# One load for the decoder weights instead of two, and three small loads put on another queue

## The chip, the cores and the metric

The kernel runs on one core of a Trainium2 chip. The metric is the device time of one execution in microseconds (us). Each version is run several times, and the median counts.

## The reference, cut to what matters

The input `x` is 128 sequences of 32 tokens of width 128 (4096 tokens). Two layers follow one another. The first makes a weight of its own for each sequence from a condition vector, and feeds a mixture of eight experts:

```python
U = (mu @ W_dec + b_dec).reshape(B, IN_DIM + 1, K)     # mu: 128 x 64, W_dec: 64 x 3870, K = 30
param = jnp.einsum('bik,kj->bij', U, V)                # one 129 x 128 matrix for each sequence
out = x @ param[:, :-1, :] + param[:, -1, :]
# gate: top 2 of 8 experts, softmax; each expert: gelu(out @ W1.T + b1) @ W2.T + b2
x = x + sum of the two chosen experts, weighted
```

The second layer normalises and conditions `x` in six ways, mixes them, and runs a ternary feed-forward net of hidden width 512 over the result; it is added to `x`. Only the start of the first layer, the product `mu @ W_dec`, is touched here: nothing else can begin before `U` is there, since tokens are first multiplied by `U` (30 numbers for each input channel) and `V` is folded into the experts' first weights.

## The kernel before, in words

The tokens are taken in eight blocks of 512. For each block TensorE runs the experts (`H_`, `O_`, lines 633 and 645), the mixing and the net (`F`, line 729), and the order of the steps on each engine is written out by hand in `ORDER`. Ahead of all this stands a prologue that is not tiled over tokens:

- SyncE (the queue called SP, from line 414) issues most loads. It begins with the condition `mu`, laid out as 64 x 128 and loaded twice, into the upper and the lower 64 partitions of `muT` (line 420). Then come two loads of the decoder weights into the tile `Wd`, 128 partitions x 1920 numbers (line 422): columns 0 to 1919 of the 64 rows of `W_dec` go to partitions 0 to 63, columns 1920 to 3839 to partitions 64 to 127. After them: the first block of `x` (`keep`), `W1T`, small constants, `states`, `earlyB`, the rest of `x`, `W2`, `w3s`.
- ScalarE (the queue called ACT, from line 1071) issues five loads at its start: `wd_u` (the last 30 columns of `W_dec`, 64 x 30, a view of the tile `gap`), the bias `bdec`, `Vk`, `keepP`, `earlyP`. A wait for the first memsets (`setup0`) and a small table-loading activation follow, and then the load of the bias's last row (`bdec_u`, 30 numbers).
- VectorE and ScalarE wait until semaphore `ld_wd` stands at 64 (lines 1393 and 1082), that is, for four loads at 16 each, and then turn `Wd` into `Wp` (a view of the tile `hs`) piece by piece (lines 1398 and 1399 on VectorE, 1087 and 1088 on ScalarE). GpSimd has zeroed the other halves of `Wp` (line 1479).
- TensorE runs some warming matmuls on a tile of ones (line 816), then 30 products `Wp[k] x muT` (line 831). VectorE and ScalarE add the bias and put them into `Uall` (lines 1408 and 1094). At k = 28 TensorE also waits for `wd_u` (line 824, semaphore `ld_wu`) and multiplies it by `mu` (line 825).
- With `Uall` complete, `tm` (line 543) multiplies the first block of tokens, and everything else follows.

Tokens times `U` are later split into a high and a low part; VectorE's step `tcl` (line 1367) makes the low part for blocks 3 to 7 (the words `tcl3` to `tcl7` in its order), GpSimd's step of the same name for blocks 0 to 2.

Of the kernel before, what the change touches and what calls it, by code (L numbers as in the profile page):

```python
# [37 lines left out]
def build(nc, A, out):  # L38
    B, S = A["cond_512T"].shape[1], 32
    TOK = A["xT"].shape[1]  # L40
    D = P
# [4 lines left out]
    MU, KR = A["cond_512T"].shape[0], A["V"].shape[0]  # L46
# [15 lines left out]
    with ExitStack() as ctx:  # L62
        def sb(name, shape, dt=F32, stack=ctx):
            return stack.enter_context(nc.sbuf_tensor(name, shape, dt))
# [12 lines left out]
        def sems(*names):  # L77
            return [ctx.enter_context(nc.semaphore(n)) for n in names]
# [40 lines left out]
        DH = D // 2  # L119
        Wd = sb("Wd", [P, KR * DH], stack=early)  # L120
# [4 lines left out]
        wd_u = gap[0:MU, KA + KR:KA + 2 * KR]  # L125
# [16 lines left out]
        muT = sb("muT", [P, B], stack=early)  # L142
# [79 lines left out]
        CT = nc.dram_tensor("ctm", [A["ctg"].shape[0] * A["msg"].shape[0], 3 * P], F32, kind="Internal").ap()  # L222

        ld_v, ld_wd, ld_wu, ld_bd, ld_small, ld_W1T, ld_const, ld_state = sems("ld_v", "ld_wd", "ld_wu", "ld_bd", "ld_small", "ld_W1T", "ld_const", "ld_state")
        ld_x = sems("ld_x0", "ld_x1")
        ld_w = sems(*[f"ld_w{i}" for i in range(4)])
        ld_w2 = sems("ld_experts")[0]
# [5 lines left out]
        ts_stored = sems("ts_stored0", "ts_stored1")  # L234
# [180 lines left out]
        def _(sp):  # L415
            def load(dst, src, s):
                sp.dma_start(dst, src).then_inc(s, 16)

            for at in (0, MU):
                load(muT[at:at + MU, :], A["cond_512T"], ld_wd)  # L420
            for h in range(2):
                load(Wd[h * MU:(h + 1) * MU, :], A["W_dec"][:, h * KR * DH:(h + 1) * KR * DH], ld_wd)
            load(keep[0][:, :], A["xT"][:, 0:T], x_in[0])
            load(W1T[:, :], A["W1T"], ld_W1T)
            sp.wait_ge(setup0, 1)
# [116 lines left out]
        def _(pe):  # L542
# [275 lines left out]
            for k in range(KR):  # L818
                if k % 4 == 0:
                    who = PIECES[k // 4]  # L820
                    pe.wait_ge(wd_dve if who == "v" else wd_act, PIECES[:k // 4 + 1].count(who))
                if k == 28:
                    pe.wait_ge(vt_ready, 1)
                    pe.wait_ge(ld_wu, 16)
                    pe.matmul(bank[7][0:KR, 256:256 + B], wd_u, muT[0:MU, :], start=True, stop=True)
                    pe.wait_ge(ld_small, 16)
                    pe.matmul(bank[7][0:KA, 384:384 + E], VT3, wgf, start=True, stop=True)
                if k == 20:
                    pe.wait_ge(ld_v, 32)
                    pe.transpose(bank[7][:, 384:384 + KR], Vk[:, :], ident[0:KR, 0:KR]).then_inc(vt_mm, 1)  # L830
                mm = pe.matmul(bank[k // 4][:, (k % 4) * B:(k % 4 + 1) * B], Wp[:, k, :], muT[:, :], start=True, stop=True)  # L831
                if k % 4 == 3 or k == KR - 1:
                    mm.then_inc(u_mm, 1)
            branch = [n for n, (_, words) in enumerate(ORDER["PE"]) if "br" in words.split()][0] + 1
            run(steps, ORDER["PE"][:branch])
            pe.wait_ge(low_flag, 1)
# [9 lines left out]
        def _(act):  # L846
# [224 lines left out]
            def load(dst, src, s):  # L1071
                act.dma_start(dst, src).then_inc(s, 16)

            load(wd_u, A["W_dec"][:, KR * D:KR * (D + 1)], ld_wu)
            load(bdec, A["b_dec"][:, 0:KR * D].rearrange("o (i k) -> (o i) k", k=KR), ld_bd)
            load(Vk[:, :], A["V"], ld_v)
            load(keepP[:, :], A["keepP"], ld_v)
# [23 lines left out]
        def _(dve):  # L1101
# [265 lines left out]
            def tcl(b):  # L1367

                dve.wait_ge(tc_hi, b + 1)
                if b >= 3:  # L1370
                    dve.wait_ge(ts_stored[b % 2], 16 * ((b - 1) // 2))
                dve.wait_ge(tc_lo, b)
                dve.tensor_tensor(tsS[b % 2][32:64, :], tT[b % 2][:, :], tsS[b % 2][0:32, :].bitcast(F32), ALU.subtract).then_inc(tc_lo, 1)

# [2 lines left out]
                     "flr": partial(fl_tail, TAIL["r"]), "flp": partial(fl_tail, TAIL["p"]),  # L1377
                     "for": partial(fo_tail, TAIL["r"]), "fop": partial(fo_tail, TAIL["p"]), "al": lambda i, n: al(n), "am": lambda i: s_m(),
                     "wl": lambda i, n: wl(n), "lm": lambda i: low_sum(), "tcl": lambda i, b: tcl(b), "la": lambda i: low_any(),
                     "tb": lambda i, b: tb(b), "gxl": lambda i, g: gxl(g), "bl": lambda i: b2l(), "gl": lambda i: g96l(), "top": lambda i, g: top(g), "gww": lambda i, g: gww(g),  # L1380
                     "sv": lambda i, n: (s_z, s_a, s_w, s_n, s_y, s_f, s_mix)[n](), "sml": lambda i, n: sml(n)}
# [168 lines left out]
```

## Time and profile before

| | |
|---|---|
| median of 3 runs | 434.95 us (434.4 to 435.2) |
| the profiled execution | 435.2 us, of which the span from first to last instruction is 433.4 us |
| mean granted TensorE clock | 0.982 of full |
| TensorE, VectorE, ScalarE, GpSimd busy | 95%, 73%, 67%, 28% of the span |
| moved by DMA | 45.06 MB |

The span is the time from the first to the last instruction; the execution is 1.8 us longer. Busy shares are averages over the whole span. They say little about the prologue, where TensorE waits for loads, so that stretch is read by itself: the chain that ended last, the issues of the two queues, and what the DMA engines moved.

### The profile page before, as it was taken

The page shows a single profiled execution, that of the slowest core. Times are in us where ns is not written, and L with a number is a line of the kernel's source. Part 1 is how long each engine was busy: PE and PEld are TensorE (multiplying, and loading weights), DVE is VectorE, ACT ScalarE, POOL GpSimd, SP SyncE. Part 2 cuts the span into 40 slices and gives each one's busy share as a digit, 9 for nine tenths or more (in the row PEclk, how much of TensorE's full clock was granted, in tenths as well). Part 3 has the DMA queues.
Part 4 walks back from the last instruction along what each step waited for, and adds up shares of the span by engine and source line. Part 5 has one row for each costly group of instructions (what it writes and reads, how often), then busy time and mean ns, then how long its engine had stood idle before and what let it go on. Part 6 is the DMA issues. An engine that isn't in the chain of part 4 may idle for free.

```text
span 433.4 us, 5747 instructions
## 1 busy us (share of the span) xinstructions
PE 413.8 (95%) x1804; PEld 271.8 (63%) x1804; DVE 314.5 (73%) x655; ACT 291.9 (67%) x518; POOL 119.3 (28%) x124
## 2 busy tenths in 40 slices
PE   5988999999999999999999999999999999898996
PEld 2855546544557765776666764776577556667774
DVE  4799699887996487667867666678864788666653
ACT  2577866895765876667736785686668374857654
POOL 3036401255336520235143000447035031110000
PEclk9897799999999999999999999999999999999998
DMA  7976545653444433314622260325502210000000
GB/s 204 381 330 212 138 98 155 159 188 102 118 125 113 110 112 82 106 31 124 165 52 77 48 171 0 88 60 156 181 0 65 73 56 0 2 0 24 2 24 26
DMA packets 30040, 45.06 MB, mean 104 GB/s; under 512 B 3541, under 2 KB 22458, under 8 KB 29498
## 3 DMA queue, kind: packets, MB, share of 16 engines
q1 hardware_dynamic: 25680, 32.88, 26.9%
q0 software_dynamic: 3584, 10.49, 7.3%
q10 hardware_dynamic: 746, 1.32, 1.0%
q8 instruction: 15, 0.25, 0.2%
q14 instruction: 15, 0.12, 0.1%
HBM read 40.67 MB, written 4.03 MB: 103 GB/s over the span
## 4 chain that ended last, share of the span: by engine, by line
PE 81%; DVE 10%; DMA 3%; issue 3%; ACT 3%; POOL 1%; SPq 0%; DVEq 0%; ACTq 0%
PE bank L753 21%; PE bank L651 21%; PE bank L789 7%; PE bank L699 7%; PE bank L643 6%; PE bank L738 5%; PE bank L667 2%; PE bank L831 2%; PE bank L706 2%; DMA Wd<-W_dec_in 2%; PE bank L778 1%; DMA gwbs<-gate_w 1%; PE bank L558 1%; PE bank L712 1%; PE bank L631 1%
## 5 line engine op out<-in xcount | busy, mean ns | idle before, releaser
L651 PE MATMUL bank<-mG,W 128*128 128x512 f32 x256 | 121.4, 600 | 0.2 <-DVE mG L1188 0.2
L898 ACT ACTIVATE mG<-bank,keepP 128x512 f32<-128x512 f32 x128 | 85.2, 686 | 29.1 <-PE bank L643 19.1
L1461 POOL TENSOR_TENSOR rstd<-ve,mhalf 128x4 f32<-128x4 f32 x24 | 32.4, 1352 | 205.3 <-DVE ve L1203 205.2
L1188 DVE TENSOR_TENSOR mG<-mG,gwbs 128x1024 f32<-128x1024 f32 x64 | 77.3, 1218 | 2.0 <-DMA gwbs<-gate_w 0.7
L651 PEld LDWEIGHTS bank<-mG,W 128*128 128x128 f32 x256 | 48.0, 192 | 40.0 <-issue 35.6
L643 PE MATMUL bank<-ts,A 96*128 96x512 f32 x128 | 64.2, 544 | 1.8 <-ACT mG L898 1.1
L963 ACT ACTIVATE G<-bank,keepP 128x512 f32<-128x512 f32 x48 | 32.2, 691 | 27.9 <-PE bank L753 27.6
L1442 POOL DMA_INDIRECT gp<-pgb_in,ixall x32 | 35.8, 1118 | 27.1 <-issue 9.2
L753 PE MATMUL bank<-hB_h,h2w_h 128*128 128x512 f32 x96 | 39.8, 414 | 0.0
L1445 POOL DMA_INDIRECT gcm<-ctm,ixcm x32 | 36.4, 1136 | 9.8 <-issue 9.4
L753 PE MATMUL bank<-hA_h,h1w_h 128*128 128x512 f32 x96 | 38.7, 403 | 0.0
L753 PE MATMUL bank<-hB_l,h2w_h 128*128 128x512 f32 x96 | 37.7, 393 | 0.0
L753 PE MATMUL bank<-hA_l,h1w_h 128*128 128x512 f32 x96 | 37.6, 392 | 0.0
L643 PEld LDWEIGHTS bank<-ts,A 96*128 96x128 f32 x128 | 24.3, 195 | 20.2 <-issue 11.3
L1273 DVE TENSOR_TENSOR hC_l<-G,hC_h 128x1024 fp32r<-128x1024 f32 x12 | 14.7, 1224 | 29.0 <-ACT hC_h L988 26.0
L955 ACT ACTIVATE G<-bank,hs 128x512 f32<-128x512 f32 x24 | 16.5, 686 | 12.9 <-PE bank L738 12.8
L1260 DVE SCALAR_TENSOR_TENSOR G<-G,bank 128x512 f32<-128x512 f32 x24 | 16.4, 684 | 9.2 <-ACT G L955 8.8
L753 PEld LDWEIGHTS bank<-hA_h,h1w_h 128*128 128x128 f32 x96 | 18.1, 188 | 5.1 <-issue 1.4
L753 PEld LDWEIGHTS bank<-hB_h,h2w_h 128*128 128x128 f32 x96 | 18.1, 188 | 5.0 <-issue 1.4
L753 PEld LDWEIGHTS bank<-hB_l,h2w_h 128*128 128x128 f32 x96 | 18.1, 188 | 4.7 <-issue 1.0
L738 PE MATMUL bank<-fin_h,w_h 128*128 128x512 f32 x48 | 20.8, 432 | 0.0
L1273 DVE TENSOR_TENSOR hB_l<-G,hB_h 128x1024 fp32r<-128x1024 f32 x12 | 14.5, 1222 | 8.4 <-ACT hB_h L988 8.2
(242 smaller groups left out, 782.0 us busy)
## 6 DMA issues: line engine op xcount, KB each, us to landing
gwbs<-gate_w SPq DMA_DIRECT2D x32, 512.0 KB
keep<-xT_in SPq DMA_DIRECT2D x8, 256.0 KB, 6.2
outT<-keep SPq DMA_DIRECT2D x8, 256.0 KB, 2.0
t_split<-tsS SPq DMA_DIRECT2D x7, 192.0 KB
ts<-t_split SPq DMA_DIRECT2D x7, 192.0 KB
W1T<-W1T_in SPq DMA_DIRECT2D x1, 1024.0 KB, 10.4
W<-W2T_in SPq DMA_DIRECT2D x1, 1024.0 KB, 12.7
hs<-h1T_in SPq DMA_DIRECT2D x1, 1024.0 KB, 8.5
```

The costliest lines, as they stand in the source:

```text
L643: pe.matmul(HM[n % 2][:, :], A96[:, c * P:(c + 1) * P], ts[b % 2][:, :], start=True, stop=True).then_inc(h_mm, 1)
L651: mm = pe.matmul(OACC[:, :], W2[:, e * HC + c, :], mG[n % NMG][:, c, :], start=False, stop=(e == E - 1 and c == HC - 1))
L699: mm = pe.matmul(XL[:, :], wmix[:, m, :], src[:, :], start=False, stop=(m == 3))
L738: mm = pe.matmul(FB[use % 3][:, :], w12[a][:, w_, k * P:(k + 1) * P], fin[x_][:, :], start=(n == 0), stop=(n == end))
L753: mm = pe.matmul(FB[use % 3][:, :], w[a][:, kc, c * P:(c + 1) * P], src[x_][:, kc, :], start=(kc == 0 and n == 0), stop=(kc == FC - 1 and ...
L789: mm = pe.matmul(tail_bank(j, FC + k), w[a][:, kc, c * P:(c + 1) * P], src[x_][:, kc, j.cols], start=(kc == 0 and n == 0), stop=(kc == FC ...
L898: act.activation(mG[e % NMG][:, c % HC, :], HM[n % 2][:, :], ACT.Gelu, bias=b1c[:, c:c + 1]).then_inc(m_gelu, 1)
L963: act.activation(G[:, k % FC, :], FB[(b * USES + FC + k) % 3][:, :], ACT.Gelu, scale=fsc[:, k + FC:k + FC + 1])\
L1188: dve.tensor_tensor(mine, mine, gate.unsqueeze(1).broadcast_to([P, HC, TT, P]), ALU.mult).then_inc(m_q, 1)
L1442: pool.indirect_dma_start(out=gp[b % 2][:, t, :], out_offset=None, in_=A["pgb"], in_offset=bass.IndirectOffsetOnAxis(ap=ixall[:, 0, j:j + ...
L1445: pool.indirect_dma_start(out=gcm[b % 2][:, t, :], out_offset=None, in_=CT, in_offset=bass.IndirectOffsetOnAxis(ap=ixcm[:, j:j + 1].bitcas ...
L1461: step(pool.tensor_tensor(rstd[:, n, :], ve[:, n, :], mhalf[:, :], ALU.pow))
```

## The change

The two loads of `Wd` become one load whose source is a pattern of three dimensions: 2 halves, 64 rows, 1920 columns. Its destination is the whole tile, 128 partitions. The two loads of `muT` are issued by ScalarE, ahead of its own five, and `wd_u` now raises `ld_wd` too, which therefore again ends at 64 (one load of `Wd`, two of `muT`, one of `wd_u`); the semaphore `ld_wu` and TensorE's wait for it go. In VectorE's `tcl` a condition is dropped from a wait.

```diff
-            for at in (0, MU):
-                load(muT[at:at + MU, :], A["cond_512T"], ld_wd)
-            for h in range(2):
-                load(Wd[h * MU:(h + 1) * MU, :], A["W_dec"][:, h * KR * DH:(h + 1) * KR * DH], ld_wd)
+            load(Wd[:, :], A["W_dec"][:, 0:KR * D].rearrange("m (h c) -> h m c", h=2), ld_wd)
             load(keep[0][:, :], A["xT"][:, 0:T], x_in[0])
...
                     pe.wait_ge(vt_ready, 1)
-                    pe.wait_ge(ld_wu, 16)
                     pe.matmul(bank[7][0:KR, 256:256 + B], wd_u, muT[0:MU, :], start=True, stop=True)
...
-            load(wd_u, A["W_dec"][:, KR * D:KR * (D + 1)], ld_wu)
+            for at in (0, MU):
+                load(muT[at:at + MU, :], A["cond_512T"], ld_wd)
+            load(wd_u, A["W_dec"][:, KR * D:KR * (D + 1)], ld_wd)
...
                 dve.wait_ge(tc_hi, b + 1)
-                if b >= 3:
-                    dve.wait_ge(ts_stored[b % 2], 16 * ((b - 1) // 2))
+                dve.wait_ge(ts_stored[b % 2], 16 * ((b - 1) // 2))
```

## Rows read from the trace of the kernel before

**Rows 1.** The page: span, busy time and share of each engine.

```profile
span 433.4 us, 5747 instructions
...
PE 413.8 (95%) x1804; PEld 271.8 (63%) x1804; DVE 314.5 (73%) x655; ACT 291.9 (67%) x518; POOL 119.3 (28%) x124
```

**Rows 2.** The chain that ended last, 0 to 64 us: start, length, what.

```profile
1.97 0.60 SPq L417
2.61 6.53 DMA Wd<-W_dec_in
9.17 0.39 DVE hs L1398
...
10.12 6.33 PE bank L831 x40
...
16.62 1.98 PE bank L831 x16
...
19.78 0.74 ACT Uall L1094 x2
```

**Rows 3.** Timeline, 0 to 24 us: start, length, engine, line, operation, count.

```profile
0.73 1.21 SPq L417 DMA_DIRECT2D muT<-cond_512T_in  x2
...
1.97 1.24 SPq L417 DMA_DIRECT2D Wd<-W_dec_in  x2
...
3.51 0.48 ACTq L1072 DMA_DIRECT2D earlyP<-earlyP_in  x1
...
10.12 6.33 PE L831 MATMUL bank<-muT,hs 128*128 128x128 f32 x40 [3.94 <-DVE hs L1399]
...
14.69 1.93 DVE L1408 TENSOR_TENSOR Uall<-bank,gap 128x512 f32<-128x512 f32 x2 [1.35 <-DMA gap<-b_dec_in]
...
20.66 1.12 PE L558 MATMUL bank<-keep,Uall 128*30 128x32 f32 x32 [0.91 <-ACT Uall L1094]
```

**Rows 4.** DMA issues, 0 to 60 us: count, size of each, us to landing.

```profile
W1T<-W1T_in SPq DMA_DIRECT2D x1, 1024.0 KB, 10.4
...
Wd<-W_dec_in SPq DMA_DIRECT2D x2, 480.0 KB, 5.7
...
earlyP<-earlyP_in ACTq DMA_DIRECT2D x1, 657.5 KB, 10.6
...
keepP<-keepP_in ACTq DMA_DIRECT2D x1, 83.0 KB, 6.2
muT<-cond_512T_in SPq DMA_DIRECT2D x2, 32.0 KB, 2.2
...
gap<-b_dec_in ACTq DMA_DIRECT2D x1, 0.1 KB, 10.5
```

**Rows 5.** DMA from 398 to 403 us, one store of 128 rows: packets by size, issue.

```profile
DMA packets 145, 0.28 MB, mean 56 GB/s; under 512 B 16, under 2 KB 16, under 8 KB 144
...
outT<-keep SPq DMA_DIRECT2D x1, 256.0 KB, 2.0
```

**Rows 6.** DMA from 106.2 to 109.3 us, seven loads of few rows.

```profile
DMA packets 152, 0.08 MB, mean 26 GB/s; under 512 B 40, under 2 KB 136, under 8 KB 152
...
OG<-gate_parts SPq DMA_DIRECT2D x3, 16.0 KB
idx<-ic_row_in SPq DMA_DIRECT2D x2, 10.0 KB
idx<-im_row_in SPq DMA_DIRECT2D x2, 6.0 KB
```

**Rows 7.** Stretches: PE, PEld, DVE, ACT, POOL busy, PEclk, DMA share, GB/s.

```profile
2.00:9.00 7.00, 4.17 (x8) 1.56 (x6) 2.20 (x6) 1.54 (x2) 2.10 (x2) 1.00 0.88 199
9.00:13.00 4.00, 2.88 (x18) 2.91 (x19) 3.64 (x10) 3.62 (x6) 0.00 (x0) 0.78 1.04 433
...
10.12:16.45 6.33, 6.33 (x41) 6.21 (x41) 4.83 (x10) 4.51 (x13) 0.00 (x0) 0.73 1.03 357
16.55:19.72 3.17, 3.17 (x25) 2.68 (x24) 2.45 (x6) 1.60 (x6) 0.00 (x0) 1.00 1.04 413
```

More of the change, by code:

```diff
@@ L222, in build @@
         CT = nc.dram_tensor("ctm", [A["ctg"].shape[0] * A["msg"].shape[0], 3 * P], F32, kind="Internal").ap()
-        ld_v, ld_wd, ld_wu, ld_bd, ld_small, ld_W1T, ld_const, ld_state = sems("ld_v", "ld_wd", "ld_wu", "ld_bd", "ld_small", "ld_W1T", "ld_const", "ld_state")
+        ld_v, ld_wd, ld_bd, ld_small, ld_W1T, ld_const, ld_state = sems("ld_v", "ld_wd", "ld_bd", "ld_small", "ld_W1T", "ld_const", "ld_state")
         ld_x = sems("ld_x0", "ld_x1")
```

## The prediction

> **What bounds the kernel now.** I read the page first: TensorE is busy for 95% of the span [rows 1], so the body of the kernel is TensorE's and the change leaves it alone. What the change touches lies ahead of the body, so the second view is the chain that ended last, in order of time, over the first microseconds [rows 2]. Its first long piece is the load of `Wd`: the second half is issued at 2.61 and lands at 2.61 + 6.53 = 9.14 us. Then two turning copies, then TensorE's products at 10.12, which run on without a gap worth naming until 19.7, then ScalarE's last piece of `Uall` at 19.78, and the first tokens at 20.66 [rows 3]. Between 9.14 and 20.66 everything is a consequence of the landing: a microsecond on the landing is a microsecond on the end. The third view is the issues of the two queues with their landing times [rows 3, 4], the fourth the packets of single transfers [rows 5, 6], and the last the rates in stretches [rows 7].
>
> **What the change does to the landing of `Wd`.** The new load is the first on SP. It begins at 0.73 instead of 1.97 and 2.61, since `muT`'s two issues (1.21 us together) are gone from in front [rows 3]. Taken alone that is a gain of 1.2 us or more. What decides is on how many DMA engines it runs.
>
> The marks in the trace tell how many engines a transfer used. A store of 128 rows of 2 KB shows 16 marks under 512 B beside its 128 data packets (144 under 8 KB) [rows 5]: sixteen engines. Between 106.2 and 109.3 us seven small loads land [rows 6]. By the kernel, `idx<-ic_row` has 5 rows and `idx<-im_row` has 3 (two of each), and each of the three loads of `OG` is a pattern of 8 x 4 x 128, 32 rows of 512 B. Data packets of under 2 KB are 136 - 40 = 96, which is 3 x 32; larger ones are 152 - 136 = 16, which is 2 x (5 + 3). Marks are 40, which is 2 x 5 + 2 x 3 + 3 x 8. So `OG` with its 32 rows ran on 8 engines, not 16: what counted was the size of the outermost dimension of the pattern, 8, and not the number of rows. At sixteen engines each the seven would have left 112 marks.
>
> The new source pattern has 2 as its outermost dimension (`h`, 64 rows within each half, in strides that can't be merged: 1920 columns within rows of 3870). Its destination counts 128. No row shows a transfer whose two sides differ so; by the reading above, the number of engines must divide both, which leaves 2. This agrees with the Trainium skill, page "DMA: Bandwidth & Descriptors", section "Why a DMA increments its semaphore by 16 and not by 1": the engines of a copy are the largest number up to 16 that divides the slowest dimension of both patterns. By that rule the sum is the one below; by one 128-partition load on all engines it would be the first rival's.
>
> The sum, then, for two engines:
> - Bytes: 2 x 480 KB [rows 4] over 2 engines is 491,520 B for each.
> - The pace of one engine: 433 GB/s at a share of 1.04 is 26.0 GB/s for a busy engine [rows 7], and 491,520 / 26,000 = 18.9 us. By 433 / 16 = 27.1 GB/s it would be 18.1. I take 18.5, as the stretch also holds small packets, which lower its mean.
> - The other queue shares these two engines meanwhile: `muT` 64, `keepP` 83, `earlyP` 657 KB [rows 4] and about 38 KB in `wd_u`, `bdec` and `Vk` (by the kernel's shapes) are 842 KB, a sixteenth of them 53.9 kB, at 26 GB/s 2.1 us. Between 0 (served after) and 4 (small packets cost more than their bytes); 2.0 taken.
> - What a transfer costs beyond its bytes: `muT` of 32 KB lands 2.2 us after its issue [rows 4], nearly all of it fixed; 2.1.
> - Landing: 0.73 + 2.1 + 18.5 + 2.0 = 23.3 us. Before it was 9.14, so +14.2 us.
>
> The old `Wd` was slower than its bytes asked: 199 GB/s at a share of 0.88 between 2 and 9 us is 14.1 GB/s for a busy engine [rows 7]. Both old loads wrote only 64 of the 128 partitions with sixteen engines at once, and the next stretch, of loads over all partitions, ran at 26. I read this as sixteen writers on half the partitions. Two writers with a half each shouldn't meet it; if they do, see the third rival.
>
> **What follows the landing.** TensorE's products start 1 us after it, as now. Their clock: from 10.12 to 16.45 the mean granted clock was 0.73, part of it at the lower level of 1.2 GHz, after TensorE had been idle for 3.94 us, from 6.2 [rows 3]; from 16.55 to 19.72 it was 1.00, at 2.4 GHz [rows 7]. Twenty products took 6.33 us, and eight took 1.98 at full clock [rows 2], so twenty would take 5.0 and the dip cost 1.3 us. Afterwards TensorE is idle from 6.2 to about 24 and starts at the lower level rather than falling to it later. That costs between nothing and a second dip of 1.3; 0.4 taken. The stall for the last bias row (1.35 us on VectorE up to 14.69 [rows 3]) goes, as that row is there long before 24. It is worth nothing: TensorE never waited for it, and the copies catch up before TensorE's last products.
>
> Total +14.2 + 0.4 = +14.6 us on the profiled execution (435.2, of it 433.4 span): 449.8. The median was 0.25 lower, so 449.5.
>
> **The rest of the change.**
> - The loads behind `Wd` on SP queue up on its two engines. `keep`, `W1T` and all others up to `w3s` are about 5.1 MB by the kernel's shapes, 0.32 MB for each engine, 12.3 us at 26 GB/s. They are in by about 36, `keep` and `W1T` first (80 KB an engine, 3.1 us, so by 26.5). Their first use, now at 20.66 and 21.7, comes at about 35. Without this cover they would add up to those 3.1 us. The other fourteen engines are done earlier.
> - ScalarE issues two loads more, 1.2 us by SP's price for the same [rows 3]. Behind them stand `wd_u`, `bdec`, `Vk`, `keepP`, `earlyP` (3.51 becomes 4.7) and ScalarE's table-loading activation. All are hidden by the wait until 23. `w12s`, issued after ScalarE's turning, moves with the landing; it is used tens of microseconds later.
> - `ld_wd` now also waits for `wd_u`, and VectorE's and ScalarE's turning stand behind it. It is 7.5 KB behind `muT`, in long before 23. TensorE's dropped wait at k = 28 was passed at once. Nothing.
> - VectorE's `tcl` runs for blocks 3 to 7 alone, so the condition was always true: the same instructions. Nothing.
>
> **The rivals.**
> 1. Faster: the load runs on sixteen engines, eight rows each. Speaking for it: the destination has 128 partitions, and no row shows an outer dimension of 2 against 128. Against it: `OG`'s 8 marks for 32 rows [rows 6]. Then 983 KB at 433 GB/s take 2.3 us, and with 2.1 fixed and the small packets between it lands at about 5.4. Products start at 6.4. They take 9.6 less the dip's 1.3, to 14.7. But the last bias row, 10.5 us behind its issue now [rows 4], is behind `earlyP` and holds VectorE's four pieces of 1 us until about 10.5, so `Uall` is complete at about 15.5 to 16 instead of 20.5: -4.5 us, 430.5. The Trainium skill speaks for this one as well: "DMA: Bandwidth & Descriptors", section "Rules for kernel authors", advises one 128-partition transfer in place of two to disjoint halves; the trace has no such transfer of `Wd`.
> 2. No change: sixteen engines, but `muT` and `wd_u`, now in small packets that alternate with the large ones, end the wait as late as `Wd` did, at about 9. For it: `keepP`, 83 KB behind smaller loads on that queue, took 6.2 us to land [rows 4]. Against it: `muT` is first there. 435.
> 3. Much slower: two engines at the pace of the old load, 14.1 GB/s: 491,520 B take 34.9 us, the landing is at 39.7, +30.5 and the clock: 466. For it: no row shows a long transfer on two engines. Against it: the stretch after `Wd` at 26.
>
> **How the numbers follow.** My forecast 0.87, rival one 0.08, rival two 0.02, rival three 0.03. The forecast's own range: the engine's pace (18.1 to 18.9), the other queue (0 to 4) and the clock (0 to 1.3) give +11.8 to +17.9, 446.7 to 452.8; with loads that queue behind added, up to 455. 445.5 to 455 leaves out the rivals and little of the forecast, under 2 in 10. Within 0.2% (0.9 us) is what a measurement can't tell from no change: 0.02; faster 0.08; slower 0.90.
>
> **What would show it.** `Wd` should be one issue of 960 KB, first on SP, landing 21 to 24 us after its issue. VectorE's first turning copy should stand at about 23 and wait for this load, the first tokens at about 35. Between 8 and 20 us the DMA share should be near 2 of 16 engines once the other loads are through. From the first tokens on, the chain should be as before, 14 to 15 us later. If the first copy comes before 9 us, the reading of the marks was wrong and rival one holds. If it comes near 40, rival three does.

## The result, and the profile after

The changed kernel takes 455.48 us, the median of 4 runs (453.87 to 456.99), beside 434.67 us for the kernel before (4 runs, 432.74 to 435.2). The ratio is 1.0487, with a 95% interval of 1.0435 to 1.0539. So the change costs 20.8 us. The forecast was slower by 14.6 us, at 449.5, with a range of 445.5 to 455.0: the direction held, and the time is 0.5 us above the range.

The page of the changed kernel, with the lines that answer to [rows 1], the line of the granted clock (40 equal slices of the span, in tenths of full speed) and the packets, megabytes and share of `q1`. That is SP's own queue: the packets of `muT` left it when ScalarE took them over, as the first experiment shows.

```profile
span 454.7 us, 5746 instructions
...
PE 414.7 (91%) x1804; PEld 272.5 (60%) x1804; DVE 314.6 (69%) x655; ACT 292.0 (64%) x518; POOL 118.5 (26%) x124
...
PEclk9559969999999999999999999999999999999998
...
q1 hardware_dynamic: 25490, 32.82, 25.9%
```

The engines do the same work as before: TensorE is busy for 414.7 us against 413.8, VectorE for 314.6 against 314.5. Only the span grew, by 21.3 us. The profiled execution took 456.51 us. Nearly all of the new time is idle. The line of the clock shows where: in slices two and three of 40 (11 to 34 us) the granted clock is about half, and TensorE has nothing to do there until 30.91.

The chain that ended last, from the start to 45 us (start, length, what); it answers to [rows 2]:

```profile
0.74 0.56 ACTq L1068
1.32 0.61 ACTq L1068
1.96 27.98 DMA gap<-W_dec_in
29.97 0.39 DVE hs L1395
...
30.91 6.94 PE bank L827 x40
38.03 1.98 PE bank L827 x16
...
41.19 0.74 ACT Uall L1092 x2
```

The first turning copy starts at 29.97 instead of 9.17, 20.8 us later. The chain names `wd_u` (a view of `gap`), but `Wd`, `muT` and `wd_u` raise one semaphore, and the trace can't say which of them came last. The experiment with the large load alone tells it below.

The timeline of the same execution (start, length, engine, line, operation, count, and in brackets the idle time before it with what ended it); it answers to [rows 3]:

```profile
0.72 0.75 SPq L417 DMA_DIRECT2D Wd<-W_dec_in  x1
...
2.76 3.97 SPq L417 DMA_DIRECT2D G<-keepB_in  x3
...
8.43 4.11 SPq L417 DMA_DIRECT2D iota<-iota_in  x2
...
14.52 4.76 SPq L417 DMA_DIRECT2D b2f<-b_in  x3
...
29.84 0.46 SPq L417 DMA_DIRECT2D w3s<-w3T_in  x1
...
30.91 6.94 PE L827 MATMUL bank<-muT,hs 128*128 128x128 f32 x40 [24.50 <-DVE hs L1396]
...
42.07 1.12 PE L555 MATMUL bank<-keep,Uall 128*30 128x32 f32 x32 [0.91 <-ACT Uall L1092]
```

The first tokens start at 42.07 instead of 20.66: +21.4 us, of which 20.8 is the landing and 0.6 the clock (6.94 us for the products instead of 6.33). The span grew by as much as the first tokens moved, so nothing was lost or given back after them. New, and not forecast, are SP's own issues: three small loads took 3.97 us, two took 4.11, three took 4.76, where they took 0.95, 0.66 and 0.95 in the kernel before. The last load of the prologue leaves at 29.84 instead of 13.36.

Stretches of the same execution, as in [rows 7] (busy time of PE, PEld, DVE, ACT, POOL, then the granted clock, the busy share of the 16 DMA engines and GB/s):

```profile
2.00:6.00 4.00, 4.00 (x7) 1.57 (x6) 2.20 (x6) 1.17 (x1) 2.10 (x2) 1.00 0.83 261
6.00:10.00 4.00, 0.41 (x2) 0.01 (x1) 0.00 (x0) 0.37 (x2) 0.00 (x0) 1.00 1.04 242
...
14.00:18.00 4.00, 0.00 (x0) 0.00 (x0) 0.00 (x0) 0.00 (x0) 0.00 (x0) 0.50 0.14 53
...
22.00:26.00 4.00, 0.00 (x0) 0.00 (x0) 0.00 (x0) 0.00 (x0) 0.00 (x0) 0.50 0.54 155
```

From 14 to 18 us a share of 0.14 is 2.2 engines, and they move 53 GB/s: two engines at about 26, alone. Ahead of that stretch all engines are busy with `keep`, `W1T` and `earlyP` as well, but at a low pace: 242 GB/s at a share of 1.04, where the kernel before moved 433 GB/s at the same share [rows 7]. From about 20 us on there is a second wave, which the forecast had not foreseen.

### The profile page after: what moved, and what is told of

It reads as the page before. It is cut to its first block, busy times and chain, and to the rows that moved or that the text cites. A ratio compares the mean times of both kernels' runs of the same rounds, so it can differ in the third digit from the quotient of the medians.

```text
span 454.7 us, 5746 instructions
## 1 busy us (share of the span) xinstructions
PE 414.7 (91%) x1804; PEld 272.5 (60%) x1804; DVE 314.6 (69%) x655; ACT 292.0 (64%) x518; POOL 118.5 (26%) x124
## 3 DMA queue, kind: packets, MB, share of 16 engines
q1 hardware_dynamic: 25490, 32.82, 25.9%
## 4 chain that ended last, share of the span: by engine, by line
PE 78%; DVE 8%; DMA 7%; ACT 3%; issue 2%; POOL 1%; ACTq 0%; DVEq 0%
PE bank L648 21%; PE bank L750 20%; PE bank L786 6%; PE bank L696 6%; PE bank L640 6%; DMA gap<-W_dec_in 6%; PE bank L735 5%; PE bank L664 2%; PE bank L827 2%; PE bank L703 2%; PE bank L775 1%; DMA gwbs<-gate_w 1%; ACT mG L894 1%; PE bank L628 1%; PE bank L709 1%
## 5 line engine op out<-in xcount | busy, mean ns | idle before, releaser
L750 PE MATMUL bank<-hB_h,h2w_h 128*128 128x512 f32 x96 | 39.7, 414 | 0.0
L827 PE MATMUL bank<-muT,hs 128*128 128x128 f32 x60 | 9.7, 332 | 24.5 <-DVE hs L1396 24.5
L951 ACT ACTIVATE G<-bank,hs 128x512 f32<-128x512 f32 x24 | 16.5, 687 | 12.9 <-PE bank L735 12.9
L827 PEld LDWEIGHTS bank<-muT,hs 128*128 128x128 f32 x60 | 9.2, 244 | 24.9 <-issue 24.9
```

The costliest lines, as they stand in the source:

```text
L750: mm = pe.matmul(FB[use % 3][:, :], w[a][:, kc, c * P:(c + 1) * P], src[x_][:, kc, :], start=(kc == 0 and n == 0), stop=(kc == FC - 1 and ...
```

## The experiments

All times are in us. Each ratio is against the kernel before, run beside it on the same chip. The ratios stand as recorded: they aren't simply the quotients of the two medians named, and differ from these by up to 0.34%. Eight of the experiments take a copy of `W_dec` (`W_rows`, `W_cut`) or of `mu` (`mu_rows`) that is laid out in another order ahead of the launch; the numbers and their count are the same.

### The two halves back, the rest of the change kept

```diff
-            load(Wd[:, :], A["W_dec"][:, 0:KR * D].rearrange("m (h c) -> h m c", h=2), ld_wd)
+            for h in range(2):
+                load(Wd[h * MU:(h + 1) * MU, :], A["W_dec"][:, h * KR * DH:(h + 1) * KR * DH], ld_wd)
```

with both waits on `ld_wd` at 80.

> The changed kernel with its one load of Wd split again into the two loads of 64 rows; muT and wd_u stay on ScalarE's queue and on the same semaphore. Theory (the outermost dimension of 2 confines the one load to two DMA engines): the landing is back at 8 to 9 us, TensorE's products start at 9 to 10 us, and the time is 433.5 us, 1.2 under the kernel before, since muT is no longer in front on SP. Rival (moving muT and wd_u to ScalarE's queue is what delays the wait): the first turning copy stays near 30 us and the time near 455 us.

Measured: 434.96 (10 runs) beside 435.67 (19 runs); the ratio is 0.9998 (0.9969 to 1.0028). The packets of SP's queue in the kernel before and in this one, and the issues up to 75 us with their landing times:

```profile
q1 hardware_dynamic: 25680, 32.88, 26.9%
```

```profile
q1 hardware_dynamic: 25520, 32.82, 26.8%
```

```profile
Wd<-W_dec_in SPq DMA_DIRECT2D x2, 480.0 KB, 5.8
...
muT<-cond_512T_in ACTq DMA_DIRECT2D x2, 32.0 KB, 5.9
...
gap<-W_dec_in ACTq DMA_DIRECT2D x1, 7.5 KB, 7.6
```

All of the loss is in the single load. The packets give its engines. From 25680 to 25520 are the two loads of `muT`, 2 x (64 rows + 16 marks), which went to ScalarE's queue. With two loads of `Wd`, of 16 marks each, there are 25520 packets, with the one load 25490. The data packets are the same 128 rows, so the one load leaves 32 - 30 = 2 marks. It ran on two engines.

The gain that was expected from `Wd`'s earlier start didn't come. `Wd` was in at about 7 us, but the first copy stood at 9.84: `wd_u`, 7.5 KB, issued at 2.25, took 7.6 to land. It now holds the semaphore that it didn't raise before. `muT` took 5.9 instead of the 2.2 of [rows 4]. Both are small packets on the other queue, and it is their start that is late: in this trace those of `muT`, 0.05 us long, start 1.8 to 5.4 us after the first packet of `Wd`.

### The single load alone, in the kernel before

```diff
-            for h in range(2):
-                load(Wd[h * MU:(h + 1) * MU, :], A["W_dec"][:, h * KR * DH:(h + 1) * KR * DH], ld_wd)
+            load(Wd[:, :], A["W_dec"][:, 0:KR * D].rearrange("m (h c) -> h m c", h=2), ld_wd)
```

with both waits on `ld_wd` at 48.

> The kernel before with the one load of Wd alone; muT stays on SP in front of it, wd_u on its own semaphore. Theory of the two engines: the first turning copy at 30 to 31 us and 454 to 457 us, the whole loss of the change. Rival (the moved loads): 435 us.

Measured: 456.52 (4 runs), ratio 1.0481 (1.042 to 1.0543). The chain:

```profile
1.98 28.85 DMA Wd<-W_dec_in
30.85 0.39 DVE hs L1397
```

This is the whole of the loss, +20.9 beside the changed kernel's +20.8, and here the wait bears the name of `Wd`: `muT` is issued ahead of it on the same queue, and `wd_u` raises a semaphore of its own and landed 2.4 us after its issue. Moving `muT` and `wd_u` made nothing worse under the cover of the long load.

### The same load from an array of 128 rows

```diff
-            load(Wd[:, :], A["W_dec"][:, 0:KR * D].rearrange("m (h c) -> h m c", h=2), ld_wd)
+            load(Wd[:, :], A["W_rows"], ld_wd)
```

> The changed kernel with the same one load, but from an array of 128 rows of 1920 columns that the host lays out (the two halves under each other), so that both sides of the transfer have 128 as their outermost dimension. Theory of the two engines: 16 engines, landing at 5 to 6 us, products at 6 to 7 us, and, with the bias row landing at about 10.5 us and holding VectorE, a time of 430 to 431 us, under the kernel before by 4. Rival (one load of 960 KB at the head of the queue is itself what hurts, whatever its pattern): first copy near 30 us, 455 us.

Measured: 436.28 (10 runs), ratio 1.0022 (0.9996 to 1.0048). A line of the page, the issues and two lines of the timeline:

```profile
q1 hardware_dynamic: 25504, 32.82, 27.1%
```

```profile
Wd<-W_rows_in SPq DMA_DIRECT2D x1, 960.0 KB, 4.8
...
gap<-W_dec_in ACTq DMA_DIRECT2D x1, 7.5 KB, 7.8
```

```profile
9.83 0.39 DVE L1395 COPY hs<-Wd 64x256 f32<-64x256 f32 x1 [5.59 <-DMA gap<-W_dec_in]
...
12.49 0.53 SPq L417 DMA_DIRECT2D w3s<-w3T_in  x1
```

The destination, bytes, count of rows and count of instructions are those of the changed kernel. The source's outermost dimension is 128 instead of 2, and its rows lie one behind the other instead of 15,480 B apart. Marks are 14 more (25504 - 25490), so 16 engines, and the time from issue to landing falls from about 29 us to 4.8. The distance of the rows isn't the cause: in the next experiment two engines read the old array at 27 GB/s each. The time expected was missed, for the same reason as above: `wd_u` landed at 9.8 and took `Wd`'s place. SP's last load left at 12.49, so its long issues came with the two-engine load.

### The neighbours held back until the load is in

```diff
+            sp.wait_ge(ld_wd, 64)        # SP, between Wd and keep
...
-            load(earlyP[:, :], A["earlyP"], ld_small)
...
             act.wait_ge(ld_wd, 64)
+            load(earlyP[:, :], A["earlyP"], ld_small)
```

> The changed kernel, but SP waits for ld_wd before it issues keep, W1T and all that follows, and ScalarE issues earlyP after the same wait: while Wd comes in on its two engines, the other fourteen have next to nothing to move. It asks why the landing was 29.9 us and not the 23.3 us forecast. Theory A (the packets of the two engines, 291 ns when alone, are slowed to 400 to 600 ns while the other engines write to the same memory): landing at 22 to 22.5 us, products at 23 us, a time of 447 to 449 us. Theory B (two engines need this long for this source by themselves, whatever the others do): landing stays at 28 to 30 us, 455 us or more, as the other loads come later too.

Measured: 449.06 (4 runs), ratio 1.0326 (1.026 to 1.0392). The chain and a stretch:

```profile
1.96 20.55 DMA gap<-W_dec_in
22.53 0.39 DVE hs L1396
```

```profile
14.00:18.00 4.00, 0.00 (x0) 0.00 (x0) 0.00 (x0) 0.00 (x0) 0.00 (x0) 0.50 0.13 55
```

The load lands at 22.5 instead of 29.9. With both halves written by one engine each, the pace is 55 GB/s, 27 for each of two engines, where the sum had used 26.6 (491,520 B in 18.5 us). So the pace of the load itself was forecast right, and 7.4 us come from the other loads.

### Only the later loads held back

```diff
             load(keep[0][:, :], A["xT"][:, 0:T], x_in[0])
             load(W1T[:, :], A["W1T"], ld_W1T)
             sp.wait_ge(setup0, 1)
+            sp.wait_ge(ld_wd, 64)
```

> The changed kernel, with SP waiting for ld_wd before the small constants, states, earlyB and the rest of x; keep, W1T and earlyP still come in beside Wd. It tells which neighbours slow the two engines. If the bursts after 19 us (states, earlyB, keep, x) carry part of the delay as the packet times of the changed kernel suggest, the landing is at 26.5 to 28 us, between the 22.5 of the quiet kernel and the 29.9 of the change. If only W1T, keep and earlyP matter, it stays at 29 to 30 us; if only the later loads matter, it is at 22.5 to 23 us.

Measured: 452.93, a single run (435.3 before, 12 runs). The chain:

```profile
1.96 24.65 DMA gap<-W_dec_in
26.64 0.39 DVE hs L1396
```

The landing falls from 29.9 to 26.6, so the small constants, `states`, `earlyB` and the rest of `x` are worth 3.3 of the 7.4; `keep`, `W1T` and `earlyP`, which run beside `Wd` from the start, are worth the other 4.1 (26.6 - 22.5).

The packets of `Wd` in the three traces tell how. With the others held back nearly all of the 64 on an engine take 0.29 us each, and the mean is 0.305. With `keep`, `W1T` and `earlyP` beside them the mean is 0.342, and in the changed kernel 0.372, with many packets at up to 0.6 us while the others run. For 64 packets that is 19.5, 21.9 and 23.8 us; from the first packet to the last they need 19.8, 23.8 and 26.6. So of 6.8 us more, 4.3 are packets of the load that last longer, and 2.5 are gaps between them. In eight of the gaps on each engine, 0.195 us long, one of `earlyP`'s eight packets runs: 1.6 us.

### More engines: patterns with an outermost dimension of 4 and 8

```diff
-            load(Wd[:, :], A["W_dec"][:, 0:KR * D].rearrange("m (h c) -> h m c", h=2), ld_wd)
+            load(Wd[:, :], A["W_cut"].rearrange("m (h c) -> h m c", h=4), ld_wd)   # 4 x 32 x 1920; or h=8: 8 x 16 x 1920
```

> The changed kernel with the same numbers of Wd laid out by the host as 32 rows of four pieces, loaded by one transfer whose pattern is 4 x 32 x 1920 instead of 2 x 64 x 1920. Theory (the size of the outermost dimension is the number of engines): each of four engines has 32 packets; at the 0.41 us a packet that the change's 26.6 us for 64 show, and 3.3 us around them, the landing is at 15 to 17 us and the time 440 to 443 us. Rival (any three-dimensional source pattern in strides is slow): landing at 30, 455 us.

> The same with 8 x 16 x 1920. Theory: 16 packets for each of eight engines, Wd landing at 9 to 11 us, first copy at 9.8 to 11 us (wd_u lands at about 9.8 in any case), time 435 to 437 us. Rival: landing at 30, 455 us; or, if only an outer dimension of 2 is bad, both this and the one with 4 at e3's 9.8 us and 436 us.

Measured: with 4 the time is 452.45 (4 runs), ratio 1.0381 (1.0333 to 1.0428), with 8 it is 441.34 (4 runs), ratio 1.0125 (1.0081 to 1.0169). The first copy stands at 26.37 and 16.44. The line of the page and of the chain, for the one and for the other:

```profile
q1 hardware_dynamic: 25492, 32.82, 27.5%
...
26.37 0.39 DVE hs L1395
```

```profile
q1 hardware_dynamic: 25496, 32.82, 27.2%
...
16.44 0.39 DVE hs L1395
```

The marks follow the outermost dimension exactly: 25490, 25492, 25496 and 25504 for 2, 4, 8 and 128 are 25488 plus 2, 4, 8 and 16 engines. Both times missed what was expected by some 10 and 5 us. Twice the engines took off only 3.6 us of the landing (29.97 to 26.37), where half the bytes for each should have taken off 9.

### The same two with the neighbours held back

The line of the last diff and the three of the quiet experiment together.

> e10_outer4 (pattern 4 x 32 x 1920) with the other loads held back as in e4_quiet, so that the four engines are alone. In e10 the four engines took until 26.4 us, hardly less than the two engines' 29.9. Theory P (engines that write partitions 32 apart at the same moment share one way into the memory, so four engines move no more than two): share of the DMA engines 4 of 16, 0.25, but still 50 to 55 GB/s, and the landing at 21 to 23 us, as with two engines alone. Theory N (the neighbours' loads alone slowed the four engines): 100 to 108 GB/s and the landing at 12 to 14 us.

> e11_outer8 (pattern 8 x 16 x 1920) with the other loads held back in the same way. Theory P: eight engines, 16 partitions apart, share four ways: a share of 0.5, 100 to 110 GB/s, landing at 12 to 14 us. Theory N: 200 to 215 GB/s and the landing at 7.5 to 9 us.

Measured: a single run each, 446.01 and 438.22 (435.09 before). The first copy stands at 19.22 and 12.34. A stretch and a line of the chain of the one with 4, and of the one with 8:

```profile
10.00:14.00 4.00, 0.00 (x0) 0.00 (x0) 0.00 (x0) 0.00 (x0) 0.00 (x0) 0.65 0.25 66
...
19.22 0.39 DVE hs L1396
```

```profile
6.00:10.00 4.00, 1.41 (x4) 0.49 (x2) 0.00 (x0) 0.00 (x0) 0.00 (x0) 1.00 0.52 134
...
12.34 0.39 DVE hs L1396
```

Alone, four engines move 66 GB/s and eight 134, not 104 and 208. A share of 0.25 is four busy engines at 16.5 GB/s each, one of 0.52 is 8.3 busy engines at 16.1, where the two of the changed kernel have 27. The slowness of four and eight is therefore in the load itself and not only in its neighbours. Both came nearer to theory P than to N, though faster than P had it (66 for 50 to 55, 134 for 100 to 110). The pattern suggests a cause. If each engine takes one index of the outermost dimension, then with 4 the engines begin at partitions 0, 32, 64 and 96, with 8 at every sixteenth, with 2 at 0 and 64: the pace is low where engines write partitions 32 apart at the same moment, and full where the two are 64 apart.

The packets fit it: alone on two engines they take 0.29 us, and with four and eight most lie between 0.29 and about twice that. A rival is the source, since the rows of `W_cut` lie 30,720 and 61,440 B apart. Rows that lie apart don't slow sixteen engines as such: the 128 rows of 6,144 B of `xTr`, 16,384 B apart, took 0.234 us each in the kernel before, 26 GB/s. But these very distances were not tried with another destination, so the runs don't exclude it. The Trainium skill, page "SBUF — State Buffer", section "Door 1: The DMA port swizzle (why `[64,N]` ≈ `[32,N]`)", has a mechanism that fits: partitions 32 apart go through one port, and those 64 apart through two. By that rule four engines share two ports and eight share four; the measured 66 and 134 are 33 for each such port, above the 27 that one engine moved. That the pairs meet at a port is argued from the page and not shown by a run.

### What the sixteen-engine load can bring

Three steps from the kernel with `W_rows`, each on the one before. First, `wd_u` is taken off the shared semaphore:

```diff
-            load(wd_u, A["W_dec"][:, KR * D:KR * (D + 1)], ld_wd)
+            load(wd_u, A["W_dec"][:, KR * D:KR * (D + 1)], ld_wu)      # PE waits for ld_wu again; waits on ld_wd at 48
```

> The kernel with the 128-row load of Wd, and wd_u back on a semaphore of its own with TensorE's wait at k = 28. In e3_rows128 Wd landed at 5.5 us, but the first turning copy stood at 9.8, when wd_u landed. Theory (wd_u, 7.5 KB behind muT on ScalarE's queue, is now the last of the four loads and takes the place of Wd): the first copy at 6.6 to 7.3 us, held by muT, products from about 8 us; as the last bias row still lands at about 15 and holds the copies of U, the time is only 0.3 to 1.0 us under the kernel before, 434 to 435. Rival (the turning waits for something else, such as Wd itself): first copy at 9.8 us, time unchanged.

Measured: 434.36 (6 runs) beside 435.3 (12 runs), ratio 0.9956 (0.9916 to 0.9997). The timeline:

```profile
7.94 0.39 DVE L1396 COPY hs<-Wd 64x256 f32<-64x256 f32 x1 [3.70 <-DMA muT<-cond_512T_in]
...
15.31 1.87 DVE L1406 TENSOR_TENSOR Uall<-bank,gap 128x512 f32<-128x512 f32 x2 [3.21 <-DMA gap<-b_dec_in]
```

The wait moved twice. The first copy is at 7.94 and waits for `muT`, and what it gained is then held up on VectorE, 3.21 us, by the bias's last row (0.1 KB, issued last on ACT's queue). This profiled execution was the slowest of the six, 438.34. Next, that row is loaded ahead of `Vk`, `keepP` and `earlyP`:

```diff
             load(bdec, A["b_dec"][:, 0:KR * D].rearrange("o (i k) -> (o i) k", k=KR), ld_bd)
+            load(bdec_u, A["b_dec"][:, KR * D:KR * (D + 1)].rearrange("o k -> k o"), ld_bd)
...
-            load(bdec_u, A["b_dec"][:, KR * D:KR * (D + 1)].rearrange("o k -> k o"), ld_bd)
```

> e7_rows128_own with the load of the last bias row issued ahead of Vk, keepP and earlyP on ScalarE's queue. Theory (the bias row is the next bound): it lands at 9 to 10 us, TensorE runs through from 8 us, the first tokens are at 17 to 18.5 us instead of 20.7, time 432 to 433 us against 435 before. Rival (loads of x and W1T or the clock take the place): no more than 0.5 us under e7.

Measured: 433.63 (7 runs), ratio 0.9931 (0.9899 to 0.9964). The timeline:

```profile
8.10 0.39 DVE L1396 COPY hs<-Wd 64x256 f32<-64x256 f32 x1 [3.86 <-DMA muT<-cond_512T_in]
12.29 1.04 DVE L1406 TENSOR_TENSOR Uall<-bank,gap 128x512 f32<-128x512 f32 x1
```

VectorE's stall is gone. The first tokens stayed at 19.59, though 17 to 18.5 was expected, since in this profiled execution TensorE's first twenty products ran at the lower clock for part of the time (6.33 us, and 4.70 in the one of the step before). Last, `muT` comes as one load of 128 rows, first on SP:

```diff
+            load(muT[:, :], A["mu_rows"], ld_wd)
             load(Wd[:, :], A["W_rows"], ld_wd)
...
-            for at in (0, MU):
-                load(muT[at:at + MU, :], A["cond_512T"], ld_wd)
```

with both waits on `ld_wd` at 32.

> e8_rows128_bias with muT laid out by the host as 128 rows and loaded by one transfer, first on SP, ahead of Wd. Theory: muT lands at 3 us, Wd, issued at 1.3, at 6 us, products from 7 us, first tokens at 16 to 17.5 us, time 431 to 432 us: 1 us under e8. Rival: muT was not what held the copy, no difference from e8.

Measured: 431.35 (4 runs, 430.51 to 433.6), ratio 0.9875 (0.9837 to 0.9912): faster than the kernel before by about 1%, and than the changed one by 5%. The issues and the timeline:

```profile
Wd<-W_rows_in SPq DMA_DIRECT2D x1, 960.0 KB, 5.3
...
muT<-mu_rows_in SPq DMA_DIRECT2D x1, 64.0 KB, 2.0
...
gap<-W_dec_in ACTq DMA_DIRECT2D x1, 7.5 KB, 2.8
```

```profile
6.46 0.39 DVE L1395 COPY hs<-Wd 64x256 f32<-64x256 f32 x1 [2.22 <-DMA Wd<-W_rows_in]
...
16.32 1.12 PE L556 MATMUL bank<-keep,Uall 128*30 128x32 f32 x32 [0.92 <-ACT Uall L1092]
```

At last `Wd` ends the wait again, at 6.46 instead of 9.17, and the first tokens start 4.3 us earlier than in [rows 3]; the medians differ by 3.95, and the ratio gives 5.4. `muT` lands after 2.0 and `wd_u` after 2.8; both are now the first of their queues, at 0.73 and 0.74, ahead of `Wd` at 1.17.

## Why the prediction was wrong, by its own steps

- **Two engines: right.** The reading of the marks [rows 5, 6] gave it, and the experiments show it in both directions: 2, 4, 8 and 16 marks for outermost dimensions of 2, 4, 8 and 128, with the destination, the bytes and the rows the same. The rule of the Trainium skill that the prediction weighed (page "DMA: Bandwidth & Descriptors", section "Why a DMA increments its semaphore by 16 and not by 1") is borne out by all four.
- **The pace of the two engines, 18.5 us for 491,520 B: right.** 53 and 55 GB/s in the stretches where they are alone; with the neighbours held back the load landed at 22.5, where the sum without its term for others says 21.3. The 1.2 between them is room for what that kernel still had beside `Wd`: `muT`, `wd_u`, `bdec`, `Vk` and `keepP`.
- **The step that failed: what the others cost.** The sum had a term of 2.0 us for the other queue, bounded by 0 and 4, worked out from that queue's bytes alone (842 KB, a sixteenth of them on each engine). SP's own loads were counted as standing behind `Wd` and costing it nothing. The landing came at 29.9, not 23.3, and the two runs with loads held back put 7.4 us of the wait on the others, in two parts, whose sizes rest on one trace of each kernel. `keep`, `W1T` and `earlyP`, which fill the other fourteen engines from 2 to 10 us, cost 4.1. The later loads cost 3.3: they are on the same SP queue but were issued over the whole wait, up to 29.84, and those of 128 rows came in beside `Wd` from about 20 us on. The prediction had them all queued behind it. Against the sum without the term, 21.3, the landing of 29.9 makes the term 8.6 us instead of 2.0: these 7.4 and the 1.2 above. What the sum did price, the other queue's packets taking turns with `Wd`'s on the two engines, was about right: `earlyP`'s took 1.6 us, and all gaps 2.5. What it put at nothing is that the load's own packets last longer while other engines are at work, 4.3 us. Its upper bound of 4 was the error of the range too, as it covered the bytes of one queue alone.
- **"Two writers with a half each shouldn't meet it": right for the two among themselves, with a reason that doesn't carry.** The slowness of the old `Wd` in [rows 7] was read as sixteen writers on half the partitions. The runs with four and eight engines, over all 128 partitions, show it as well (16.5 and 16.1 GB/s for a busy engine), so it isn't only the half; which partitions are written at one time is the reading that fits, with the source not excluded. The two engines don't slow each other: alone they move 27 GB/s each. But beside other loads their packets lasted up to 0.6 us instead of 0.29, and from 6 to 10 us all sixteen engines moved only 242 GB/s. Whether those packets meet other writers at the same partitions, or something else that all loads share, no run tells.
- **The clock: +0.4 taken, +0.6 measured** (6.94 us against 6.33), inside the bounds of 0 and 1.3. The granted clock was 0.50, which is 1.2 GHz, from 12 us on, after TensorE's last warming matmuls at about 6.4, and the mean was 0.66 over the first twenty products, beside 0.73 before.
- **The rest costs nothing: right in the changed kernel, and only there.** The run with the single load alone has the whole loss, so the moved `muT`, the shared semaphore, the dropped wait and `tcl` add nothing. But "in long before 23" was the cover of a long wait. Where `Wd` was quick, `muT` took 5.9 us to land and `wd_u` 7.6 to 7.8, and `wd_u` ended the wait at 9.8. That is the second rival's mechanism.
- **Everything downstream moves as one: right.** First tokens +21.4, span +21.3.
- **The first two rivals** split the case of sixteen engines, 0.08 for 430.5 and 0.02 for 435. The run from 128 rows is that case, and it came out as the second: 436.28, with `wd_u` ending the wait. The 430.5 was a sum in which `muT` and `wd_u` weren't late. The 431.35 of the last experiment took `wd_u` off the semaphore, the bias row forward and `muT` in front as well.
- **The third rival** (14.1 GB/s for each engine) is excluded by the stretches. The landing of 29.9 lies between the forecast's 23.3 and the 39.7 of this rival, and nothing in between had a case of its own: the range ended at 455.

## What to carry to other kernels

Before two loads are made one, look at the outermost dimension of both sides of the pattern: here it, not the count of rows or bytes, set the number of DMA engines, and the marks in the packet counts show it afterwards. A transfer on few engines is not only slow by its bytes: here the other loads slowed it by a further 7.4 us, and its queue issued the loads behind it late, so bound such a term by the loads of all queues and not of one. A semaphore shared by a large load and a few small ones waits for the last of them, and small loads issued behind a large one's packets may well be that last one.

## What the runs showed of the hardware that was not expected

- The engine that issues a load on few DMA engines is held up in what it issues next. SP's loads of one or a few rows took 3.97 us for three, 4.11 for two and 4.76 for three while the two-engine load ran. Its last load left at 29.84 with two engines, 29.47 with four, 19.12 with eight and 12.49 with sixteen. What it waits for isn't shown.
- Two, four and eight engines alone moved 52 to 55, 66 and 134 GB/s, so going from two to four gave only about a quarter more. That engines writing partitions 32 apart at one time share their pace is the reading that fits.
- Other loads lengthen the packets of a transfer on two engines, from 0.305 us on average to 0.372, beside taking turns with them.
- Small loads on one queue, issued just after a large load on the other, landed 5.9 us (`muT`, 32 KB) and 7.6 to 7.8 us (`wd_u`, 7.5 KB) after their issue; issued ahead of it, `muT` first on the large load's own queue and `wd_u` first on the other, they took 2.0 (`muT` as one load of 64 KB) and 2.8.
